# Spreading a norm's row statistics over three batches, and moving biases and a top-2 choice in an attention and expert kernel

## What was changed

Three things move.
- Only group 0 of the attention norm's statistics stays in batch one, at pair 5, and its shift at pair 7. Groups 1 and 2 go to batch two (pairs 2 and 3, the shift at pair 7), group 3 to batch three (pairs 2 and 4). On GpSimd the two powers of batch two stand between the first six and the next five tiles of the scatter.
- The four bias additions of batch one go from GpSimd to VectorE, in the places where batch two has them.
- `choose_second` is cut into four pieces, which stand behind stack splits 2, 4, 5 and 6 of batch one, and no longer behind split 7.

```diff
+GROUPS = {"first": (0,), "second": (1, 2), "third": (3,)}
 # GpSimd
             def attn_rstd(b, g):
-                need(pool, b, "a_var", g + 1)
+                need(pool, b, "a_var", GROUPS[b.kind].index(g) + 1)
...
                     row_rstd(b, 2)
+                    row_rstd(b, 3)
                     attn_rstd(b, 0)
-                    row_rstd(b, 3)
-                    attn_rstd(b, 1)
-                    attn_rstd(b, 2)
+                if b.kind == "third":
                     attn_rstd(b, 3)
                 if b.kind == "second":
                     need(pool, b, "slots_set", 1)
                     pool.wait_ge(once["zeroed"], 16 * 3)
-                    scatter(range(11))
+                    scatter(range(6))
+                    attn_rstd(b, 1)
+                    attn_rstd(b, 2)
+                    scatter(range(6, 11))
...
-                transfers = b.kind in ("second", "last")
+                transfers = b.kind in ("first", "second", "last")
                 if not transfers:
                     bias_v(0)
 # ScalarE
             def norm_xa(b):
-                if b.kind == "first":
-                    need(act, b, "a_shift", 1)
+                need(act, b, "a_shift", {"first": 1, "second": 2}.get(b.kind, 0))
 # VectorE
-            def attn_shift(b):
-                need(dve, b, "a_rstd", 4)
-                V.scalar_tensor_tensor(out=a_shift[:], in0=a_mv[:, :, 0], scalar=-1.0, in1=a_rstd[:],
+            def attn_shift(b, g):
+                need(dve, b, "a_rstd", GROUPS[b.kind].index(g) + 1)
+                at = slice(4 * g, 4 * g + 4)
+                V.scalar_tensor_tensor(out=a_shift[:, at], in0=a_mv[:, at, 0], scalar=-1.0, in1=a_rstd[:, at],
                                        op0=ALU.mult, op1=ALU.mult).then_inc(sem["a_shift"], 1)
...
-                transfers = second or last
+                transfers = first or second or last
...
-                    if first and 2 <= s <= 5:
-                        attn_stats(b, s - 2, link)
+                    if first and s == 5:
+                        attn_stats(b, 0, link)
+                    if second and s in (2, 3):
+                        attn_stats(b, s - 1, link)
+                    if b.kind == "third" and s == 2:
+                        attn_stats(b, 3, link)
                     if transfers and s == 4:
                         bias_v(b, 0)
...
-                    if first and s == 6:
-                        attn_shift(b)
+                    if first and s == 7:
+                        attn_shift(b, 0)
+                    if second and s == 7:
+                        attn_shift(b, 1)
+                        attn_shift(b, 2)
+                    if b.kind == "third" and s == 4:
+                        attn_shift(b, 3)
...
                     split_stack(b, p)
-                if first:
-                    choose_second(b, link)
+                    if first and p == 2:
+                        second_gate(b, link)
+                    if first and p == 4:
+                        second_rank(b, link)
+                    if first and p == 5:
+                        second_expert(b, link)
+                    if first and p == 6:
+                        gate_weights(b, link)
```

More of the change, by code:

```diff
@@ L138 @@
 }
-LINKS = {"first": 40, "second": 22, "third": 10, "mid": 10, "last": 19}
+LINKS = {"first": 34, "second": 26, "third": 12, "mid": 10, "last": 19}
 once_in = lambda kind, n: tuple(n if k == kind else 0 for k in KINDS)
@@ L171 @@
     "rx_copied": once_in("first", 4), "ez_done": once_in("first", 2), "r_var": once_in("first", 4),
-    "r_rstd": once_in("first", 4), "r_normed": once_in("first", 4), "a_var": once_in("first", 4), "a_rstd": once_in("first", 4),
-    "a_shift": once_in("first", 1), "ranked": once_in("first", 1),
+    "r_rstd": once_in("first", 4), "r_normed": once_in("first", 4), "a_var": (1, 2, 1, 0, 0), "a_rstd": (1, 2, 1, 0, 0),
+    "a_shift": (1, 2, 1, 0, 0), "ranked": once_in("first", 1),
     "slots_set": once_in("second", 1), "rank_copied": once_in("second", 1),
@@ L1080, in attn_stats @@
             def attn_stats(b, g, link):
-                need(dve, b, "r_normed", g + 1)
+                need(dve, b, "r_normed", g + 1 if b.kind == "first" else 0)
                 for n in range(4 * g, 4 * g + 4):
@@ L1108, in choose_best, with second_gate, second_rank, second_expert @@
                 link(V.tensor_tensor(o1, r1, bc(p1, EXPERTS), ALU.is_equal))
-            def choose_second(b, link):
-                ranks = rank[:].unsqueeze(1).to_broadcast([P, TILES, EXPERTS])
+            def second_gate(b, link):
                 link(V.scalar_tensor_tensor(out=rg, in0=o1, scalar=-4.0, in1=gates, op0=ALU.mult, op1=ALU.add))
                 link(V.tensor_reduce(v2, rg, AX_X, ALU.max))
+            def second_rank(b, link):
+                ranks = rank[:].unsqueeze(1).to_broadcast([P, TILES, EXPERTS])
                 link(V.tensor_tensor(rm, rg, bc(v2, EXPERTS), ALU.is_equal))
                 link(V.tensor_tensor(r2, rm, ranks, ALU.mult))
+            def second_expert(b, link):
                 link(V.tensor_reduce(p2, r2, AX_X, ALU.max))
@@ L1119, in choose_second, with gate_weights @@
                                 ALU.add).then_inc(sem["ranked"], 1)
+            def gate_weights(b, link):
                 link(V.tensor_tensor(p1, v1, v2, ALU.add))
```

## The computation

```python
def _L0_attn_ref(x, ...):
    xn = layer_norm(x, gamma_in)          # a second norm, of rows normalized already
    q, k, v = xn @ Wq * scale, xn @ Wk, xn @ Wv      # 16 heads of 64
    attn = softmax(causal(q @ k.T))
    out = attn @ v
    adj = clip(attn + eye, 0, 1); deg = sum(adj, -1)
    feats = v
    for l in range(2):
        h = adj @ (feats @ gnn_w[l] + gnn_b[l]) / deg
        feats = gelu(h + feats)
    return layer_norm((out + feats @ lin_w + lin_b) @ Wo, gamma_out)
def _L0_ffn_ref(x, ...):
    gates = sigmoid(x @ Wg)
    vals, idx = top_k(gates, 2); vals /= vals.sum(-1)
    shared = silu(x @ Ws1) * (x @ Ws3) @ Ws2
    routed = # the two chosen experts of each row, weighed by vals
    return (shared + routed) / 3
xn = _layernorm(x)
x = x + _L0_attn_ref(xn, ...) + _L0_ffn_ref(xn, ...)
```

## Where the time went without the edit

| | before |
|---|---|
| time, median of 3 runs | 633.0 us (631.7 to 634.63) |
| the profiled execution: time, span | 633.3 us, 631.6 us |
| busy share of the span: PE, VectorE, ScalarE, GpSimd | 88%, 75%, 69%, 44% |
| chain that ended last, by engine | PE 40%, DVE 23%, issue 15%, ACT 13%, POOL 7% |

### Its profile

One profiled execution on the slowest core, in us unless ns is written; L12 is line 12 of the kernel. 1 busy time (PEld: TensorE's weight loads), 2 busy tenths in 40 slices (PEclk: granted clock), 3 DMA queues, 4 the chain that ended last, 5 costly groups with the idle time before them and its releaser, 6 DMA issues.

```text
span 631.6 us, 13892 instructions
## 1 busy us (share of the span) xinstructions
PE 553.5 (88%) x4578; PEld 495.7 (78%) x4578; DVE 475.0 (75%) x1528; ACT 432.7 (69%) x1248; POOL 275.4 (44%) x195
## 2 busy tenths in 40 slices
PE   3798776797799999999999999999999999999744
PEld 3588666686688888898988989789897989888734
DVE  4689987776867867678677778687777777677984
ACT  4487744788368885887659885777758875689521
POOL 4723960077952335024621255024350246837840
PEclk9699999999899999999999999999999999999978
DMA  8400000011014213013040221203130130113200
GB/s 234 176 1 10 1 1 2 0 57 53 2 55 122 69 42 104 25 51 95 20 121 10 76 72 54 78 18 102 43 103 24 52 97 18 42 44 92 64 18 17
DMA packets 47541, 35.78 MB, mean 57 GB/s; under 512 B 5872, under 2 KB 45168, under 8 KB 47216
## 3 DMA queue, kind: packets, MB, share of 16 engines
q1 hardware_dynamic: 45136, 30.18, 16.5%
q0 software_dynamic: 2048, 4.20, 2.3%
q10 hardware_dynamic: 288, 0.52, 0.3%
HBM read 25.71 MB, written 9.18 MB: 55 GB/s over the span
## 4 chain that ended last, share of the span: by engine, by line
PE 40%; DVE 23%; issue 15%; ACT 13%; POOL 7%; DMA 0%; POOLq 0%; DVEq 0%; ACTq 0%
ACT work L765 5%; PE psum L1429 5%; PE psum L1431 4%; PE psum L1430 4%; POOL rows L637 4%; PE psum L1527 3%; PE psum L1542 3%; PE psum L1535 3%; PE psum L1460 3%; DVE work L996 3%; DVE negmax L999 3%; PE psum L1503 2%; PE psum L1466 2%; PE psum L1505 2%; PE psum L1504 2%
## 5 line engine op out<-in xcount | busy, mean ns | idle before, releaser
L765 ACT ACTIVATE work<-work,negmax 128x128 f32<-128x128 f32 (+1 forms) x256 | 114.1, 450 | 39.1 <-DVE negmax L999 38.9
L1019 DVE COPY_PREDICATED work<-ident,D 128x512 f32<-128x512 uint32 x64 | 54.4, 850 | 22.4 <-issue 22.2
L1503 PE MATMUL psum<-vh,et 128*128 128x130 f32 x256 | 51.9, 284 | 19.7 <-ACT vh L775 10.2
L694 POOL TENSOR_TENSOR vh<-vh,mx 128x1024 f32<-128x1024 f32 x16 | 40.1, 2507 | 53.2 <-DVE mx L1034 53.1
L1011 DVE TENSOR_TENSOR of_t_lo<-psum,of_t_hi 128x512 fp32r<-128x512 f32 x64 | 42.8, 689 | 27.0 <-ACT of_t_hi L839 26.8
L619 POOL TENSOR_TENSOR rstd<-var_eps,minus_half 128x2 f32<-128x2 f32 x7 | 5.0, 712 | 127.8 <-DVE var_eps L940 127.8
L1503 PEld LDWEIGHTS psum<-vh,et 128*128 128x128 f32 x256 | 38.8, 190 | 25.8 <-issue 15.6
L839 ACT CAST of_t_hi<-psum 128x512 fp32r<-128x512 f32 x64 | 36.0, 588 | 31.0 <-PE psum L1542 30.9
L770 ACT COPY et<-psum 128x384 f32<-128x384 f32 x128 | 56.0, 499 | 0.4 <-PE psum L1499 0.4
L996 DVE CUSTOM_DVE_ANT_0 work<-psum,mask 128x256 f32<-128x256 f32 x128 | 53.7, 419 | 0.0
L1499 PE MATMUL psum<-ident,work 128*128 128x128 f32 x384 | 52.6, 273 | 1.1 <-DVE work L1019 1.1
(11 more groups left out here) (235 smaller groups left out, 1872.7 us busy)
## 6 DMA issues: line engine op xcount, KB each, us to landing
blk<-in_L_ffn_We SPq DMA_DIRECT2D x117, 128.0 KB, 2.3
xb<-xs SPq DMA_DIRECT2D x39, 64.0 KB, 1.9
ys_rows<-yb SPq DMA_DIRECT2D x39, 64.0 KB, 1.6
xs<-f SPq DMA_DIRECT2D x2, 1024.0 KB, 7.0
x_in<-in_L_attn_x SPq DMA_DIRECT2D x8, 128.0 KB, 2.2
res<-yx SPq DMA_DIRECT2D x7, 128.0 KB
blk<-res SPq DMA_DIRECT2D x7, 128.0 KB
out<-blk SPq DMA_DIRECT2D x7, 128.0 KB, 1.9
```

Of the source, the lines that this page charges most:

```text
L765: nc.scalar.activation(e, e, ACT.Exp, bias=negmax[:, h, t:t + 1], scale=1.0, accum_out=D[:, h, t:t + 1]).then_inc(sem["exp_done"], 1)
L1019: V.copy_predicated(ex[:, r:r + 2, 0:3:2, :], ident[:].bitcast(U32).unsqueeze(1).unsqueeze(1).to_broadcast([P, 2, 2, P]), bc(D[:, 2 * p:2 ...
L1503: pe.matmul(dst[:, 0:VHW], et[:, i, 0:P], vh[:, 0, i, :], start=True, stop=True)
```

## On the chip

New time over old: 0.989, so faster.

The kernel with the change takes 625.99 us (median of 4 runs, 625.74 to 626.58) against 633.0 us: a ratio of 0.989, with a 95% interval of 0.9876 to 0.9904. The profiled execution took 626.13 us, its span is 624.4 us.

What follows compares the result with a forecast made beforehand. VectorE was taken to bound batch one, PE to be fuller from batch three on. Terms: -4.2 - 1.7 - 4.0 + 4.8 - 2.0 + 2.0 = -5.1 us, forecast 627.8 us, range 623 to 632.

Steps and rivals of the forecast that it cites:

- The statistics: Batch one's pairs: three of four groups of row statistics leave VectorE's path, about 1.4 us each, 4.2 us less.
- have slack there: Batch one, 42 to 74 us: VectorE busy over 96% sets the time, PE (TensorE) and ScalarE have slack.
- The biases: Batch one: four biases enter VectorE at about 1.2 us each, 4.8 us more, half of them in the tail.
- GpSimd beside the choice of the best expert: Batch one: with GpSimd rid of biases and starting its values earlier, choosing the best expert (7.5 us) takes 4 us less.
- the shift: Batch one: 1.89 us beside a busy GpSimd, it shrinks to a quarter of the row and comes later: 1.7 us less.
- The tail: Batch one behind the eighth pair: half of the biases' 4.8 us falls here and delays the second layer.
- its sentence on a slower outcome: Tail biases stretched to 2 us and more, pairs waiting for ScalarE, batch two's statistics fully exposed: 637 us; slower 0.08.
- The choice of the second experts: Between batch one's last stack split and batch two's first mask: pieces fill the splits' idle time, 2 us of 3.2 saved.
- The statistics in batches two and three: Batch two gets two groups, 2.8 us, batch three one; 2 us counted as exposed in batch two's middle.

## Afterwards

### Why the prediction was right, and where two of its steps were wrong

The prediction was 627.8 us, in a range of 623 to 632; 626.0 us were measured. (Its terms add up to -5.1 us, which from 633.0 is 627.9.) The direction is right, and the three causes that it named are those that the runs show. That the sum came so near is luck in part. Up to pair 6 (the step on VectorE that writes the diagonal of its attention weights) it counted 3.0 us (the statistics less one bias) and 1.9 were found; from there to the second half's reciprocals 4.5, and 3.5 were found. Against this it took 2.0 us for the choice of the second experts, where 2.7 to 3.0 were found, and charged 2.0 us for statistics in later batches that cost nothing.

**The main cause.** The change takes the kernel from 633.0 to 626.0 us because it shortens batch one's path in two ways of like size, and no single part does it. First, the choice of the second experts no longer stands between the batches: ScalarE's wait for batch two's first maxima falls from 3.33 us to none, and putting only the choice back behind the last split took the kernel from 626.0 to 629.1 us. Second, statistics and biases together shorten the pairs of heads by 5.4 us (from the shared expert's first step on VectorE to the reciprocals of the second half of the heads 47.74 us before, 42.34 after). The tail from there to the last stack split gives 2.3 of it back (21.11 us before, 23.40 with the change less the pieces of the choice). Alone, moving the statistics gave 630.6 us and moving the biases 632.7, against 632.8 for the kernel before, timed beside them: 2.2 us and nothing. Both together, with the choice left where it was, gave 629.1: 3.6 us.

**The statistics: wrong.** The prediction took out 4.2 us because VectorE was busy without a break and TensorE and ScalarE "have slack there". In the kernel before, TensorE was busy for 8.00 of the 8 us from 50 to 58 us, which spoke against that. VectorE was the limit only for the first part: with the statistics alone moved, the kernel was 3.6 us ahead at pair 5, and then waited 1.39 us for the scores behind 16 products of the gates on TensorE. At the diagonal of pair 6, 1.9 us were left. A busy share near 100% says who is the limit now, not how far away the next one is.

**The biases: right in kind, and more than was seen.** Three of the four took 1.22 us on VectorE, as estimated, the last one, in the tail, 3.07. But the first lies where VectorE would have waited for TensorE: with the statistics gone, it adds nothing up to the diagonal of pair 6 (28.28 us from the shared expert's first step, with it and without it), while with the statistics in place it adds 1.1 us (31.33 against 30.21). That 1.1 us, found with TensorE's granted clock at 1.00 in all these traces, is why the two parts together give more than their sum. The rest of what the single traces show beyond the sum goes with that clock. With the biases alone it was 0.50 under the last pair's products, and VectorE then waited 1.05 us for ScalarE; with the statistics alone it was 0.66 in a stretch of the tail, which took 1.2 us longer. Whether every execution of these two kernels has such a stretch isn't shown.

**GpSimd beside the choice of the best expert: right, 1.0 us too large.** The prediction counted 4.0 us for the choice and 1.7 for the shift, less one bias of 1.2: 4.5 us. The stretch from the diagonal of pair 6 to the second half's reciprocals got 3.5 us shorter (17.53 to 14.06). The choice alone fell from 7.5 to 2.9 us, but the wait for GpSimd moved in part to an instruction that had been free of it: the diagonal of pair 7 took 2.70 us instead of 0.72. Nor was it its size that made the shift long: with the statistics alone moved, and GpSimd's biases still beside it, a quarter of the row took 2.14 us, and 0.14 us in the whole change. With the biases put back on GpSimd the product with the ranks took 2.32 us again, and the whole kernel 627.8 us.

**The tail: right.** Two biases of 2.4 us were charged to it, and it became 2.3 us longer without the pieces of the choice. What the prediction feared in its sentence on a slower outcome did happen, a bias of 3.07 us beside GpSimd's weighing; but it was too little to turn the result.

**The choice of the second experts: right, undersized.** The prediction took 2.0 of 3.2 us. In the traces the pieces slow the splits by 1.0 us and free 3.3 us up to the load of the exponential's table. Another 0.7 us behind it go with TensorE's granted clock, which in that stretch was 1.00 instead of 0.73 to 0.76. So 2.7 to 3.0 us are left at batch two's shared expert; the timed differences are 2.1 us (alone) and 3.1 us (taken out of the whole).

**The statistics in batches two and three: wrong.** 2.0 us were charged, none was paid. VectorE had stood still for 1.48 us ahead of the diagonals of just those two pairs in batch two, which by the kernel's order wait for ScalarE's exponentials, and the statistics of 1.56 us fit in there. From batch two's shared expert to the table load of batch three the kernel with the statistics moved alone took 69.2 us, the kernel before 69.4 and 69.6. From batch three's shared expert to batch four's both took 71.8 us. The whole change took 70.2 us over the first of these stretches, but the kernel with only the choice moved, and all statistics in batch one, took 70.5, and in both TensorE's granted clock was lower there (0.95 and 0.94 from 115 to 190 us, against 0.98 with the statistics alone and in the kernel before).

**What stays open.** In traces of a like start (the shared expert's first step at 32.6 us) the change's span is 5.7 us shorter: 624.4 against 630.1 us. The medians differ by 7.0 us. Executions of the kernel before ranged from 631.6 to 635.7 us, those of the change from 625.7 to 626.6. The start can account for it, since it moved by 1.6 us between two profiles of the same kernel, and so can stretches in which TensorE's clock falls; that either fell unevenly in the timed runs isn't shown.

### What to carry to other kernels

Look first at what the next batch's opening step waits for: work at the end of a batch that nobody needs yet is in series with all engines, and it is cheaper in the gaps between steps even where it overfills them by a third of its size. When work leaves a saturated engine, ask how soon the next engine becomes the limit, and put what must be added into the wait that this opens; moves that are worth nothing one by one can pay together. Work moved to a later batch is free where its new engine already waits for another one at that very step: read the idle time before the step, not the busy share. And before a longer or shorter stretch of a trace is put down to an edit, look at TensorE's granted clock in it: here stretches at the lower clock were longer by about 1 us.

### What was not expected of the hardware

TensorE's granted clock in the setup differed between two executions of the same program: 0.51 and 0.88 from 22 to 34 us, that is almost throughout 1.2 GHz in the one and mostly 2.4 GHz in the other. With it the first step of the shared expert stood 1.6 us earlier, and what follows in batch one by the same. So a difference of one or two microseconds between two single traces is read from a common event behind the start, not from the span.

Inside batch one the clock fell too, and not at the same place in every kernel. With the statistics alone moved, TensorE stood idle for 2.97 us in the tail, and soon after it began again its clock was 0.50 for some 3 us. In the kernel before it stood idle for 2.91 us at that place, and the clock stayed at 1.00. With the biases alone it fell after an idle stretch of 1.98 us, and stayed at 0.50 for some 6 us.
